# Replacing one of the two large matrix products of a graph-attention layer, for 15 of 16 groups, by seven block products

## The edit

For groups 1 to 15, z is no longer four chunks with four 128-row steps of the sum each (48 matmuls of 512 columns in a group), but seven products of 256 x 256 blocks by Strassen's method in Winograd's form: seven products, two halves of 128 rows, two steps of the sum, three matmuls for the parts, each of 256 columns. Group 0 keeps the plain form. Four sums of blocks of m are formed once, by VectorE. Four sums of x's blocks (t_raw) are formed for each group by GpSimd, their high parts by ScalarE, their low parts by GpSimd. ScalarE copies intermediate products out of PSUM (keep), VectorE adds others to them (add_up), and two of the four blocks of z get their low part from GpSimd and two from VectorE. The output is written in place into x_sb, so the buffer y is gone; the DMA queue, the banks of v and the order of the work on every engine change accordingly. The first two groups have an order of their own.

```diff
+        Z_ORDER = (1, 2, 6, 5, 7, 4, 3)
+        T_ORDER = (1, 2, 0, 3)
+        A11, A21, A12, A22 = range(4)
+        LEFT = {1: A11, 2: A12, 4: A22, 5: 4, 6: 5, 7: 6, 3: 7}
+        RIGHT_SUM = {5: 0, 6: 1, 7: 2, 4: 3}
+        Z_BANK = {1: 0, 6: 0, 7: 0, 4: 0, 2: 1, 5: 2, 3: 2}
+        V_BANK = (1, 0, 2, 3)
...
         @block.tensor
...
-            def z_chunk(slot, i):
-                split_product(product[i][:], lambda c, s: m_split[:, c, s, i * P:(i + 1) * P],
-                              lambda c, s: xT[:, slot, c, s, :]).then_inc(z_ready, 1)
+            def right(k, slot, kk, t):
+                if k in RIGHT_SUM:
+                    return t_split[:, RIGHT_SUM[k], kk, t, :]
+                c = kk if k == 1 else H + kk
+                n = 1 if k == 3 else 0
+                return xT[:, slot, c, t, n * W:(n + 1) * W]
+
+            def z_product(g, slot, k):
+                if k in RIGHT_SUM:
+                    pe.wait_ge(t_low, 4 * (g - 1) + T_ORDER.index(RIGHT_SUM[k]) + 1)
+                for j in range(H):
+                    mm = split_product(product[Z_BANK[k]][:, j * W:(j + 1) * W],
+                                       lambda c, s: m_split[:, LEFT[k], c, s, j * P:(j + 1) * P],
+                                       lambda c, s: right(k, slot, c, s), chunks=range(H), starts=k in (1, 2, 5) and j == 0,
+                                       last=H - 1, goes_on=True)
+                mm.then_inc(z_done, 1)
...
+                pe.wait_ge(turned_low, halves_before(g) + 2)
+                pe.wait_ge(v_low, R if second else R * g - R + 2)
+                z_product(g, slot, 1)
+                z_product(g, slot, 2)
+                if second:
+                    pe.wait_ge(m_sums_low, H)
+                pe.wait_ge(z_kept, 3 * (g - 1) + 1)
+                z_product(g, slot, 6)
+                pe.wait_ge(v_low, R * g - R + 3)
+                z_product(g, slot, 5)
+                pe.wait_ge(z_kept, 3 * (g - 1) + 2)
+                z_product(g, slot, 7)
+                for r in (0, 1):
+                    attend(g - 1, r)
+                pe.wait_ge(z_kept, 3 * (g - 1) + 3)
+                z_product(g, slot, 4)
+                for r in (2, 3):
+                    attend(g - 1, r)
+                pe.wait_ge(z_added, 3 * (g - 1) + 2)
+                z_product(g, slot, 3)
+                if last:
+                    end_of(g, slot)
+                    return
+                pe.wait_ge(z_added, 3 * (g - 1) + 1)
+                v_tile(slot, 0)
+                logits_of(g, slot)
+                v_tile(slot, 1)
+                v_tile(slot, 2)
+                v_tile(slot, 3)
...
         @block.scalar
...
+            def keep(g, i, k):
+                act.wait_ge(z_done, z_place(k, g))
+                nc.scalar.copy(parts[:, i], product[0][:]).then_inc(z_kept, 1)
+
+            def added_part(g, i, J, n):
+                act.wait_ge(z_added, 3 * (g - 1) + i + 1)
+                nc.scalar.copy(z_block(HIGH, J, n), two_rows(parts[:, 3 + i])).then_inc(z_high, 1)
+
+            def t_part(g, i):
+                act.wait_ge(t_added, 4 * (g - 1) + i + 1)
+                nc.scalar.copy(t_split[:, i, :, HIGH, :], t_raw[:, i]).then_inc(t_high, 1)
...
+                        if not last:
+                            turn_part(0)
+                        keep(g, 0, 1)
+                        if not last:
+                            turn_part(1)
+                        added_part(g, 0, 0, 0)
+                        keep(g, 1, 6)
+                        keep(g, 2, 7)
...
         @block.vector
...
+            def add_up(g, i, k, kept):
+                dve.wait_ge(z_done, z_place(k, g))
+                dve.wait_ge(z_kept, 3 * (g - 1) + kept + 1)
+                nc.vector.tensor_tensor(parts[:, 3 + i], product[Z_BANK[k]][:], parts[:, kept],
+                                        ALU.add).then_inc(z_added, 1)
...
+            def first_step():
+                for k in range(H):
+                    add_m(k)
+                for k in range(H):
+                    m_sums_part(k)
+                turn_half(0, 0, True)
+                first_z_part(0)
+                turn_half(0, 1, True)
+                for i in range(1, C):
+                    first_z_part(i)
...
+            def step(g, half, slot, last=False):
+                if not last:
+                    turn_half(g, 0)
+                    turn_half(g, 1)
+                rest(g - 1)
+                add_up(g, 0, 2, 0)
+                dve.wait_ge(x_loaded[1 - slot], 16 * (half + slot))
+                for r in (0, 1):
+                    add_residual(g - 1, 1 - slot, r)
+                take_stats(g - 1, 1 - slot, 0)
+                add_up(g, 1, 5, 2)
+                take_stats(g - 1, 1 - slot, 1)
+                for r in (2, 3):
+                    add_residual(g - 1, 1 - slot, r)
+                z21_part(g)
+                add_up(g, 2, 3, 1)
+                for r in (2, 3):
+                    take_stats(g - 1, 1 - slot, r)
+                dve.wait_ge(stats_ready, R * g)
+                z12_part(g)
+                aggregate(range(R))
+                if not last:
+                    v_part(g, 0)
...
         @block.gpsimd
...
+            def added_part(g, i, high, J, n):
+                pool.wait_ge(z_high, C * (g - 1) + high)
+                nc.gpsimd.tensor_tensor(z_block(LOW, J, n), two_rows(parts[:, 3 + i]), z_block(HIGH, J, n).bitcast(F32),
+                                        ALU.subtract).then_inc(z_low_pool, 1)
...
+                nc.gpsimd.tensor_tensor(t_raw[:, i], in0, in1, ALU.subtract).then_inc(t_added, 1)
+
+            def t_part(g, i):
+                pool.wait_ge(t_high, 4 * (g - 1) + T_ORDER.index(i) + 1)
+                nc.gpsimd.tensor_tensor(t_split[:, i, :, LOW, :], t_raw[:, i], t_split[:, i, :, HIGH, :].bitcast(F32),
+                                        ALU.subtract).then_inc(t_low, 1)
```

More of the change, by code:

```diff
@@ L182, in steps @@
             step(0, 0, 0, first=True)
[L183 to L184 removed]
+            step(1, 0, 1, second=True)
+            with engine.Fori(0, (G - 4) // 2) as i:
                 step(2 * i + 2, i + 1, 0)
+                step(2 * i + 3, i + 1, 1)
+            step(G - 2, (G - 2) // 2, 0)
             step(G - 1, (G - 1) // 2, 1, last=True)
@@ L212, in _ @@
                                      adj_blocks[t, h, k]).then_inc(adj_loaded, 16)
[L214 to L233, removed]
+            sp.wait_ge(w_low, H)
+            sp.wait_ge(w_low_pool, C - H)
+            load_rows(1)
+            sp.wait_ge(wq_turned, C)
+            load_rows(0)
+            load_turned(1)
+            load_turned(2)
+            for g in range(G - 1):
+                if g + 3 < G - 1:
+                    load_turned(g + 3)
+                store(g)
+                if g + 2 < G:
+                    load_rows(g + 2)
             for r in range(R):
@@ L260, in v_tile, with logits_of @@
+            def v_tile(slot, r, banks=V_BANK):
+                split_product(product[banks[r]][:], lambda c, s: xT[:, slot, c, s, r * P:(r + 1) * P],
                               lambda c, s: w_split[:, c, s, :]).then_inc(v_ready, 1)
-            def logits_of(g, slot):
-                pe.wait_ge(z_low, C * g + C)
+            def logits_of(g, slot, first=False):
                 for r in range(R):
+                    if first and r == 0:
+                        pe.wait_ge(first_z_low, C)
+                        pe.wait_ge(m_kept, H)
+                    elif not first and r % H == 0:
+                        pe.wait_ge(z_low, 2 * (g - 1) + r // H + 1)
+                        pe.wait_ge(z_low_pool, 2 * (g - 1) + r // H + 1)
@@ L343, in _, with first_left @@
             pe.wait_ge(tile_low, R)
-            def step(g, half, slot, first=False, last=False):
-                if not first:
-                    pe.wait_ge(turned_low, halves_before(g) + 2)
+            def first_left(c, i, s):
+                block = (A11, A21, A12, A22)[2 * (c // H) + i // H]
+                return m_split[:, block, c % H, s, (i % H) * P:(i % H + 1) * P]
+            def first_step():
                 for i in range(C):
-                    if not first:
-                        pe.wait_ge(v_low, R * g - R + i + 1)
-                    elif i > 0:
+                    if i > 0:
@@ L352, in step @@
                         pe.wait_ge(v_low, i)
-                    if first and i == 0:
-                        for c in range(C):
+                    for c in range(C):
+                        if i == 0:
                             pe.wait_ge(m_low, c + 1)
[L356 to L360, removed]
@@ L361, in step @@
-                    if not first and i in (1, 2):
-                        attend(g - 1, 2 * i - 2)
-                        attend(g - 1, 2 * i - 1)
+                        mm = split_product(product[i][:], lambda c, s: first_left(c, i, s),
```

(147 more changed lines are left out.)

250 lines of the change are left out of this document (147 added, 103 removed).

## What the kernel has to compute

```python
def _L0_gnn_ref(feature, graph, weight, wq, wk):
    output = jnp.einsum('bni,io->bno', feature, weight)
    q = jnp.einsum('bni,io->bno', feature, wq)
    k = jnp.einsum('bni,io->bno', feature, wk)
    alpha = jnp.einsum('bno,bmo->bnm', q, k)
    alpha = jnp.maximum(alpha, 0.0) * (graph != 0).astype(alpha.dtype)
    alpha = jax.nn.softmax(alpha, axis=1)
    return jnp.einsum('bnm,bmo->bno', alpha, output)
x = _layernorm(x + _L0_gnn_ref(x, adj, L0_gnn_weight, L0_gnn_wq, L0_gnn_wk), axis=-1)
```

## Baseline

| what | value |
|---|---|
| median of 3 runs (lowest to highest) | 485.31 us (484.89 to 487.28) |
| the profiled execution's own time | 484.91 us |
| its span | 482.9 us |
| TensorE matmul busy | 472.2 us (98%) in 2335 instructions |
| VectorE busy | 300.9 us (62%) |
| ScalarE busy | 182.1 us (38%) |
| GpSimd busy | 104.6 us (22%) |
| TensorE's share of the chain that ended last | 94% |

### One profiled run, no edit

The page is one execution under the profiler, slowest core; times in us unless marked ns, Lnnn a source line. Parts: engine busy times, 40 slices in busy tenths (PEclk is TensorE's granted clock), DMA queues, the critical chain, the costliest instruction groups (busy, mean ns, idle before and its releaser), DMA issues.

```text
span 482.9 us, 6645 instructions
## 1 busy us (share of the span) xinstructions
PE 472.2 (98%) x2335; PEld 399.3 (83%) x2335; DVE 300.9 (62%) x572; ACT 182.1 (38%) x291; POOL 104.6 (22%) x116
## 2 busy tenths in 40 slices
PE   7999999999999999999999999999999999999994
PEld 5888788888888888888888888888888888888884
DVE  4665856657565665756567575656757565675656
ACT  4433343333433334343433434343343434334142
POOL 1103230503113050311305031130503113050013
PEclk9999999999999999999999999999999999999998
DMA  9997119081451808145190814609082450905022
GB/s 208 229 182 189 64 50 213 0 221 41 124 137 50 211 0 192 69 125 135 38 222 0 204 57 116 145 37 223 0 185 76 118 143 25 235 0 174 0 89 87
DMA packets 70873, 55.70 MB, mean 115 GB/s; under 512 B 18640, under 2 KB 53456, under 8 KB 70864
## 3 DMA queue, kind: packets, MB, share of 16 engines
q1 hardware_dynamic: 70416, 55.19, 45.6%
q10 hardware_dynamic: 448, 0.39, 0.3%
HBM read 38.80 MB, written 16.78 MB: 115 GB/s over the span
## 4 chain that ended last, share of the span: by engine, by line
PE 94%; DVE 2%; DMA 1%; ACT 1%; SPq 1%; issue 1%; POOL 0%; POOLq 0%; DVEq 0%; ACTq 0%
PE product L250 70%; PE raw_logits L269 9%; PE attended L303 9%; PE raw_logits L271 3%; PE raw_logits L250 1%; PE attended L250 1%; DMA x_quads<-in_x 1%; SPq L159 0%; DVE zT L529 0%; PE attended L288 0%; SPq L163 0%; DVE blocks L647 0%; DVE logits L616 0%; DVE halfT L517 0%; DVE zT L551 0%
## 5 line engine op out<-in xcount | busy, mean ns | idle before, releaser
L250 PE MATMUL product<-w_split,xT 128*128 128x512 f32 (+1 forms) x780 | 182.1, 388 | 1.7 <-DVE xT L524 1.4
L250 PE MATMUL product<-xT,m_split 128*128 128x512 f32 x768 | 181.7, 389 | 0.0
L250 PEld LDWEIGHTS product<-w_split,xT 128*128 128x128 f32 x780 | 143.7, 188 | 31.7 <-DVE xT L524 1.8
L250 PEld LDWEIGHTS product<-xT,m_split 128*128 128x128 f32 x768 | 144.1, 188 | 29.9
L775 POOL TENSOR_TENSOR xT<-halfT,xT 128x1024 fp32r<-128x1024 f32 x30 | 72.1, 2405 | 301.4 <-ACT xT L400 301.4
L551 DVE TENSOR_TENSOR v<-product,v 128x512 fp32r<-128x512 f32 x63 | 43.4, 689 | 89.6 <-ACT v L428 89.1
L424 ACT CAST zT<-product 128x512 fp32r<-128x512 f32 x64 | 37.6, 589 | 134.2 <-PE product L250 134.1
L551 DVE TENSOR_TENSOR zT<-product,zT 128x512 fp32r<-128x512 f32 x64 | 43.6, 681 | 59.0 <-ACT zT L424 58.9
L435 ACT ACTIVATE y<-y,shift,rstd 128x512 f32<-128x512 f32 x63 | 46.5, 805 | 47.1 <-POOL shift L793 47.1
L428 ACT CAST v<-product 128x512 fp32r<-128x512 f32 x63 | 36.7, 584 | 67.3 <-PE product L250 67.3
L269 PE MATMUL raw_logits<-xT,zT 128*128 128x256 f32 x256 | 60.1, 332 | 0.1
(11 more groups left out here) (64 smaller groups left out, 183.0 us busy)
## 6 DMA issues: line engine op xcount, KB each, us to landing
x_sb<-in_x SPq DMA_DIRECT2D x16, 1024.0 KB, 8.7
x_quads<-in_x SPq DMA_DIRECT2D x60, 256.0 KB, 6.3
out<-y SPq DMA_DIRECT2D x15, 1024.0 KB, 5.4
adj_sb<-in_adj SPq DMA_DIRECT2D x8, 256.0 KB, 4.4
y<-in_L_gnn_wk SPq DMA_DIRECT2D x16, 64.0 KB, 4.2
y<-in_L_gnn_wq SPq DMA_DIRECT2D x2, 512.0 KB, 5.1
out<-y SPq DMA_DIRECT2D x4, 256.0 KB, 2.0
x_sb<-in_L_gnn_weight SPq DMA_DIRECT2D x6, 128.0 KB, 4.4
```

What stands on the lines that cost most here:

```text
L250: mm = nc.tensor.matmul(bank, stationary(c, s), moving(c, t), start=(c == 0 and s == t), stop=(c == C - 1 and s == LOW))
```

## Timing with the edit

Slower: a run takes 0.72% more time than it did.

The changed kernel takes 488.63 us (median of 9 runs, 488.05 to 490.53), against 484.91 us for the kernel before in the same runs. The ratio is 1.0072, with a 95% interval of 1.0054 to 1.0091: slower by 0.7%, where 2% faster was forecast. The profiled execution has a span of 486.8 us, 3.9 us more than before.

The account below looks back on a forecast made before the run. TensorE was taken to bound the kernel, busy all 28.0 us of a group's step. 485.3 us less 12.0 gained over 15 groups plus 2.0 lost in the start gave 475.3; predicted 475 us, 469 to 482 in 8 of 10 cases.

Parts of the forecast that it names:

- What TensorE saves: In each group's z: 48 matmuls of 512 columns, 10.88 us, become 84 of 256, 10.08 us, a gain of 0.80 us.
- the gain comes 15 times: Over the 15 groups with the new z: 0.80 us gained in each, 12.0 us in all.
- the other engines keep up in steady groups: Per group GpSimd comes to some 18.4 us, ScalarE 15, VectorE 18.3, all under the new step's 27.2 us.
- The rival that the chain of copies, sums and splits would stop TensorE in each group: Inside z, keep, add, split makes TensorE wait about 1.2 us in 15 groups, 18 us, for 493 us; no separate chance.
- the loss in the start: Second group's x: GpSimd's splits and sums, about 13 us in one row, come late; estimated loss 2 us.

## Looking back

### Why the prediction was wrong

The forecast was 475 us, from a gain in every group less a small loss in the start; the kernel takes 488.63 us against 484.91.

**What TensorE saves held.** The seven block products were priced at 10.08 us a group against 10.88, and the trace after shows 10.08 us. Half the columns cost 0.53 of the time, so an eighth less arithmetic saves only 0.80 us of z. A whole steady group fell from 28.24 to 27.50 us, 0.74 us; most of the remainder goes to the attended products (2.76 us from start to start and not 2.72).

**That the gain comes 15 times did not hold.** It came whole in twelve groups, 8.9 us. In the second and the last group waits of about 1.2 us, for GpSimd's split of a sum and for the softmax's blocks, ate it.

**That the other engines keep up in steady groups held.** VectorE has 20.73, ScalarE 14.38 and GpSimd 19.87 us of work in 28 us, and TensorE does not wait. VectorE had been put at some 18.3 us; what it has more is off TensorE's path. The rival that the chain of copies, sums and splits would stop TensorE in each group for 493 us did not come.

**The step that failed is the loss in the start, put at 2 us.** That figure stood for GpSimd's split and sums of the second group's x, and there TensorE waited 1.2 us. The third group, for which nothing had been put down, lost 13.1 us, and that is the main cause of the outcome. I had added up GpSimd's work for the second group and not followed the third group's through VectorE's queue. In that queue the transposes of the next group's x stand ahead of the softmax and the splits of v. They overwrite what GpSimd reads for its four sums of x's blocks, so they wait until these end, at 79.2 us of the span, and the softmax waits with them. In the kernel before they stood inside z, at 82.18 and 86.80 us of its span, and TensorE did not wait there. Now TensorE stops for 7.47 us for v, then for 2.02 us for ScalarE's copy of a product, and at a granted clock of about half the 24 matmuls ahead of the second wait take 1.7 us longer and the 36 behind it 1.6 us.

**What shows it.** With the third group's sums left out, with their splits and copies (that group multiplies by old ones), the kernel took 481.24 us, and the transposes then waited for their load, that of the fourth group's x. It is asked for only when the transpose before it is done, and that had been put late, at 66.5 us. With the sums left out and that transpose moved 4 us up, the third group started without a wait and the kernel took 476.45 us: 12.2 us of the 13.1 were back. With nothing left out, and only that transpose, the sums and their copies moved up, it took 481.22 us. So the sums and the late load share the place: taking the one away uncovers the other. The late load comes from the order of the second group's step. For the sums the order is a part; in the last kernel GpSimd works almost without a gap from 62.46 us until they end at 74.17, so the rest may be the amount of its work, which is not settled.

**What it was not.** With TensorE kept busy in the wait by 32 matmuls whose result nobody reads the kernel took 488.99 us: the first two products ran at full clock, and the third began at 92.32 us against 91.90, when ScalarE's copy was there. So a full clock ahead of the second wait gives nothing back; the 1.6 us behind that wait stayed lost in this kernel. With the softmax put ahead of the transposes in that one step, the wait for v fell to 0.58 us and a wait of 6.01 us for ScalarE's copy took its place, at 484.98 us. With the sums alone put ahead of the layer norm's scales it took 485.98 us. In these runs a new order in one engine's queue alone moved the wait or shortened it; it went where the sums were left out and the load asked for sooner.

What stays open is how far an order with all sums kept can go below 481.22 us, and what the earlier transpose is worth alone, which was not run.

### What to carry to other kernels

Price a finer split of a matrix product by matmuls of the new size, start to start: here seven eighths of the arithmetic left 93% of that product's time, 0.74 us of a 28.24 us group. So small a gain a group, 8.9 us over twelve groups, is lost by one wait of that length, so follow the first groups one by one, each engine's queue in order, and ask of each entry what it waits for and what urgent work stands behind it. After one wait is taken away, look at once for the next in the same place: here the sums and the load were both late, and with the sums gone the load still cost 3.48 us of waiting.

### What the runs showed of the hardware

**VectorE and GpSimd hold each other up.** VectorE's operation that applies the mask reads two operands from SBUF. It took 426 ns before and takes 1196 ns in the steady groups of the changed kernel; the split of the last block of z, of 512 columns from SBUF, takes 1774 ns, against 679 ns for the one that reads PSUM. The groups of VectorE in the stretch from 118 to 448 us of the changed kernel:

```profile
L766 DVE TENSOR_TENSOR zT<-parts,zT 128x512 fp32r<-128x512 f32 x12 | 21.3, 1774 | 2.8 <-ACT zT L543 2.8
L827 DVE SCALAR_TENSOR_TENSOR logits<-logits,mask 128x256 f32<-128x256 f32 x12 | 14.4, 1196 | 0.4
L761 DVE TENSOR_TENSOR zT<-product,zT 128x512 fp32r<-128x512 f32 x12 | 8.1, 679 | 0.0
```

That is 1.9 us a group on VectorE, and off TensorE's path in steady groups. The Trainium skill, "SBUF — State Buffer", section "SBUF: two separate sides", says that a VectorE operation with two SBUF inputs and a GpSimd operation that reads SBUF take a shared pair of ports in turn, whole instructions at a time. The trace agrees: in one steady group VectorE's 1.77 us split begins at 133.34 us, just after a GpSimd split began at 133.28 us. That one ends at 134.57, VectorE's at 135.11, and the GpSimd split that follows takes 1737 ns where the one before took 1291.

A hold-up of this kind probably lay on the way to the third group's loss. In the second group's step VectorE's comparison of the adjacency took 1.91 us from 69.50 us, and 0.28 us in the first group; GpSimd was at a split of x until 71.25 us. What held it is inferred from these times. The layer norm's statistics are gathered behind it on VectorE, and GpSimd waited 0.97 us for them before the scales and the four sums, so up to 1 us of the loss may stem from it, an estimate.

**Half the columns take more than half the time.** From start to start 512 columns take 226.7 ns and 256 columns 120.0 ns at full clock, so 106.7 ns for 256 columns and 13.3 ns besides, each with a weight load of its own. This does not carry to 128 columns: the 32 matmuls of the logits, 256 and 128 columns in turn, take 3.65 us (106.19 to 109.84), 228 ns a pair, where it would give 187 ns. The Trainium skill, "TensorE: Matmul & The Clock Gate", section "Back-to-back issue gap", gives N / 2.4 + 2.5 ns for one matmul alone. By it z would have fallen from 10.36 to 9.17 us, an estimate; the trace shows 10.88 and 10.08, and the measurement decides.

**The clock follows the second wait as well as the first.** With the first wait filled for 7.4 us and the first two products at full clock (granted clock 1.00 from 76 to 88 us), TensorE waited 3.60 us, and the matmuls behind that wait ran slow again: 36 in 5.90 us against 4.32, at a granted clock of 0.66 from 92 to 96 us.
